# Slot comparisons in groups of eight columns, and five steps moved in the engines' instruction lists

## The chip, the cores and the metric

The kernel runs on one core of a Trainium2 chip. Its five engines (TensorE, VectorE, ScalarE, GpSimd, SyncE; in the profile PE, DVE, ACT, POOL, SP) each work through a list of their own in order and wait for one another by semaphores. The metric is the device time of one execution in microseconds (us). It is given as the median of several runs.

## The reference

One layer: a layer norm, then windowed attention and a mixture of experts on its result, both added to the input. Four sequences of 512 tokens, 128 features, 8 experts of width 512, two experts per token.

```python
xn = _layernorm(x, axis=-1)
out = x + attn(xn) + ffn(xn)

# attn: the key window of a query reaches 32 places to either side
h = jax.nn.relu(x @ nm_w1 + nm_b1)
m = h @ nm_w2 + nm_b2
q, k, v = m @ q_w + q_b, m @ k_w + k_b, m @ v_w + v_b
...
weights = jax.nn.softmax(scores, axis=-1)          # scores of 65 keys, scaled
return jnp.einsum('bsw,bswd->bsd', weights, v_band)

# ffn: a second norm with gamma and beta, then the two best of 8 experts
probs = jax.nn.softmax(xn @ Wr + br, axis=-1)
scores, idx = jax.lax.top_k(probs, K)
# expert: relu(xn @ W1_e + b1_e) @ W2_e + b2_e
c = jnp.einsum('ef,efh->eh', jax.nn.relu(b1), W2) + b2
output = jnp.sum(scores[..., None] * (sel_full - c_sel + c_total), axis=2)
return residual + output
```

## The kernel before, in words

Tokens lie on 128 partitions, 16 tiles of 128 tokens, four tiles to a batch. Every engine's list is written out by hand, so the order in a list is the order of the work, and an instruction that waits holds all that stands behind it on its engine.

**Front.** VectorE takes mean and variance (`norm_stats`), GpSimd the powers (`roots`), VectorE small products of these (`norm_scales`), and ScalarE writes the normalised tiles (`normed`, L667, four tiles a batch). TensorE turns the raw tiles (`turn_x`) for the router (`logits`), then the normalised ones (`turn_xn`), and runs `hidden`, `keys` and `queries` batch by batch; ScalarE copies each result out of PSUM. GpSimd writes the second norm's rows `zrow` from `xn` (L340, one instruction a batch); SyncE stores them in `zd` once `z_ok` and `gate_ok` allow it.

**Routing.** VectorE finds the two best experts of each token (L435 to L454, `mask`). TensorE's `ranks` counts the tokens of each expert ahead of each token. VectorE makes of this each token's place in the sorted list (L474 to L487): `wf`, the window of 128 places, and `rf`, the slot in it. `in_win`, `told` and `in_slot` are one-hot tables of window and slot (L491 to L498); `in_slot` takes 32 instructions, one for each token tile and choice. `tell_places` multiplies them in 32 matmuls, and `told_ps` then says which token belongs in each place: `didx`, `gidx`. The gathers of `xg` on GpSimd (L361, one for each of 32 windows) wait for `gidx`.

**The bias of the values.** `vb_bc` (L527) is added to the values and must be there before `scores(0)`, which waits for `vb_ok`: its sum uses a piece of a PSUM bank that the scores overwrite. In VectorE's list it stands behind the 32 `in_slot` instructions.

**Attention.** On TensorE's list stand `scores(0)`, `keys(3)`, `queries(3)`, `scores(1)`, `tell_places`, the `values`, then `turn_probs`, `attend` and `scores` by turns. On VectorE's list `probs_turned` and `attended` of each batch stand with the experts' small tables between them. One of these tables, `pidx`, says where each row of a result goes; its steps (L570 to L588) are spread over the part from `attended(1)` to behind `probs_turned(3)`.

**Pairs.** 39 pairs of window and expert follow: `first(j)` and `second(j)` on TensorE (eight matmul records each), `relu_step` on VectorE, `relu_last` and the scaled result `ys` on ScalarE. VectorE also adds the constant `csum` in 32 `constant_step`s, over the first 28 pairs. GpSimd scatters each result to `ysel` (L369), behind all gathers and behind `pidx_ok`. Then `ysel` is read back, added and stored.

The lines that set the order around the change, on TensorE and VectorE:

```python
            for u in range(TK):
                ins = v_.tensor_scalar(in_slot[:, u, :], iota_s[:, :], rf[:, u:u + 1], None, ALU.is_equal)
...
            dve.wait_ge(kqb_ok, 1)
            v_.tensor_tensor(vb_bc[:, :], vb_bc[:, :], vb_ps, ALU.add).then_inc(vb_ok, 1)
            maxima(0)
...
                if b == 0:
                    pe.wait_ge(fold_ok, 1)
                    pe.wait_ge(vb_ok, 1)
                    pe.wait_ge(consts, 2)
```

Of the kernel before, what the change touches and what calls it, by code (L numbers as in the profile page):

```python
# [5 lines left out]
def build(nc, x, nm_w1, nm_b1, nm_w2, nm_b2, q_w, q_b, k_w, k_b, v_w, v_b,  # L6
# [38 lines left out]
    GR = 8  # L45
    CSTEPS = 28
# [12 lines left out]
    with ctx:  # L59
# [17 lines left out]
        iota_w = sb("iota_w", [P, NW, TK], f16)  # L77
        told_v = sb("told_v", [P, TK], f16)
        iota_s = sb("iota_s", [P, P], f16)
# [57 lines left out]
        rf = sb("rf", [P, TK])  # L137
        wf = sb("wf", [P, TK], f16)
        in_slot = sb("in_slot", [P, TK, P], f16)
        in_win = sb("in_win", [P, NW, TK], f16)  # L140
        told = sb("told", [P, NW, TK], f16)
# [57 lines left out]
        def tiles(i):  # L199
# [29 lines left out]
        (ident_ok, const_step, consts, iotas, zeros_ok, warm_ok, stat, var_ok, root_ok, post, r2_ok, xn_ok, z_ok,  # L229
# [7 lines left out]
             "ident_ok const_step consts iotas zeros_ok warm_ok stat var_ok root_ok post r2_ok xn_ok z_ok cols_t "  # L237
# [63 lines left out]
        def _(pool):  # L301
# [18 lines left out]
            numbers(iota_s[:, :], [[1, P]])  # L320
            numbers(told_v[:, :], [[1, TK]], TK, -MID)

# [11 lines left out]
            numbers(iota_w[:, :, :], [[1, NW], [0, TK]]).then_inc(iotas, 1)  # L334
            roots(3)

            for b in range(B):
                pool.wait_ge(xn_ok, b + 1)
# [34 lines left out]
        def _(dve):  # L373
# [30 lines left out]
            def norm_scales(b):  # L404
# [6 lines left out]

            norm_stats(0)
# [6 lines left out]
            norm_scales(3)  # L419


            dve.wait_ge(logit_t, 1)
# [9 lines left out]
                             ALU.add).then_inc(lg_ok, 1)  # L432
            dve.wait_ge(lg_ok, 1)
# [30 lines left out]


# [21 lines left out]
            then(v_.tensor_copy(rf[:, :], pos_r[:, :]))  # L487


            with nc.allow_low_precision("whole numbers up to 2048 are exact in float16"):  # L490
                then(v_.tensor_tensor(in_win[:, :, :], iota_w[:, :, :], wf[:, :].unsqueeze(1).to_broadcast([P, NW, TK]),  # L491
                                      ALU.is_equal))
                v_.tensor_tensor(told[:, :, :], in_win[:, :, :], told_v[:, :].unsqueeze(1).to_broadcast([P, NW, TK]),
                                 ALU.mult).then_inc(told_ok, 1)
# [21 lines left out]
            def attended(b):  # L516
# [3 lines left out]
                for i in range(TB):  # L520
# [4 lines left out]
            dve.wait_ge(vb_in, 16)  # L525
            dve.wait_ge(kqb_ok, 1)
            v_.tensor_tensor(vb_bc[:, :], vb_bc[:, :], vb_ps, ALU.add).then_inc(vb_ok, 1)  # L527
# [41 lines left out]

            v_.tensor_tensor(pastn[:, :, :], past[:, :, :], count[:, 0:E - 1].unsqueeze(1).to_broadcast([P, NP, E - 1]),  # L570
                             ALU.mult)
            then(v_.tensor_tensor(pastm[:, :, :], past[:, :, :],
                                  count[:, 1:E].unsqueeze(1).to_broadcast([P, NP, E - 1]), ALU.mult))
            v_.tensor_reduce(lo[:, :], pastn[:, :, :], AX, ALU.add)
            v_.tensor_reduce(hi[:, :], pastm[:, :, :], AX, ALU.add)
            then(v_.scalar_tensor_tensor(place[:, :], ej[:, :], -float(P), iota_l[:, :], ALU.mult, ALU.add))
            probs_turned(2)
            v_.tensor_tensor(under[:, :], place[:, :], lo[:, :], ALU.is_lt)
            v_.scalar_tensor_tensor(over[:, :], hi[:, :], count[:, 0:1], place[:, :], ALU.add, ALU.is_le)
            for e in range(E):  # L580
                last = v_.scalar_tensor_tensor(sel[:, e, :], ej[:, :], float(e), didxp[:, E - 1 - e:E - 1 - e + NP],
                                               ALU.is_equal, ALU.mult)
            then(last)
            attended(2)
            probs_turned(3)
            v_.tensor_reduce(seld[:, :], sel[:, :, :].rearrange("p e j -> p j e"), AX, ALU.add)
            then(v_.tensor_tensor(under[:, :], under[:, :], over[:, :], ALU.add))
            v_.scalar_tensor_tensor(pidx[:, :], under[:, :], NOWHERE, seld[:, :], ALU.mult, ALU.add).then_inc(pidx_ok, 1)  # L588
# [34 lines left out]
            for j in range(NP):  # L623
# [25 lines left out]
        def _(act):  # L649
# [13 lines left out]
            def normed(b):  # L663
                act.wait_ge(post, 2 * b + 1)
                for i in range(TB):
                    t = TB * b + i
                    last = a_.activation(xn[:, t, :], x_sb[:, t, :], ACT.Identity, bias=nmr[:, t:t + 1],  # L667
                                         scale=root[:, b, 0, i:i + 1])
                last.then_inc(xn_ok, 1)
# [25 lines left out]
            for b in range(1, B):  # L695
                x_turned(b)
            normed(0)
            act.wait_ge(cols_t, 2)
# [3 lines left out]
            xn_turned(0)  # L702
            normed(1)
            act.wait_ge(fold_t, 1)
            a_.activation(fold[:, :, :], fold_ps, ACT.Copy).then_inc(fold_ok, 1)
            act.wait_ge(zeros_ok, 2)
            act.wait_ge(cols_ok, 2)
            hidden(0)
            xn_turned(1)
            normed(2)  # L710
            act.wait_ge(kqb_t, 1)
            a_.activation(kqb[:, 0:1], kqb_ps[:, 0:1], ACT.Identity, bias=cols[:, KB:KB + 1])
            a_.activation(kqb[:, 1:2], kqb_ps[:, 1:2], ACT.Identity, bias=cols[:, QB:QB + 1]).then_inc(kqb_ok, 1)
            act.wait_ge(kqb_ok, 1)
# [3 lines left out]
            normed(3)  # L718
# [3 lines left out]
            keys(0)  # L722
            hidden(2)
            xn_turned(3)
            queries(0)
            keys(1)
            hidden(3)
            queries(1)
            act.wait_ge(rel_ok, 1)
            a_.activation(erel[:, :, :], rel[:, :, :], ACT.Exp).then_inc(erel_ok, 1)  # L730
            keys(2)
            queries(2)
            keys(3)
            queries(3)
# [65 lines left out]
        def _(pe):  # L800
# [17 lines left out]
            def turn_xn(b):  # L818
                pe.wait_ge(xn_ok, b + 1)
# [119 lines left out]
            logits(1)  # L939
            logits(2)  # L940
# [5 lines left out]
            turn_xn(0)  # L946
# [3 lines left out]
            pe.wait_ge(w1_in, 16)  # L950
            hidden(0)
# [11 lines left out]
            keys(0)  # L963
            hidden(2)
            turn_xn(3)
            queries(0)
            keys(1)
            hidden(3)
            queries(1)
            ranks()  # L970
# [4 lines left out]
            queries(3)  # L975
            scores(1)
            tell_places()
# [90 lines left out]
```

## Time and profile before

| what | value |
|---|---|
| median of 3 runs | 179.49 us (177.77 to 179.84) |
| the profiled execution's own time | 177.75 us |
| its span, first to last instruction | 175.9 us |
| TensorE, VectorE, ScalarE, GpSimd busy | 137.6, 110.1, 86.8, 92.4 us |
| mean granted TensorE clock | 0.891 of full speed |

The own time holds 1.85 us more than the span. The busy times are sums over stages with different limits; which engine sets the end is seen only in the chain of work that ended last and in the order of time.

### The profile page before, as it was taken

The page shows a single profiled execution, that of the slowest core. Times are in us where ns is not written, and L with a number is a line of the kernel's source. Part 1 is how long each engine was busy: PE and PEld are TensorE (multiplying, and loading weights), DVE is VectorE, ACT ScalarE, POOL GpSimd, SP SyncE. Part 2 cuts the span into 40 slices and gives each one's busy share as a digit, 9 for nine tenths or more (in the row PEclk, how much of TensorE's full clock was granted, in tenths as well). Part 3 has the DMA queues.
Part 4 walks back from the last instruction along what each step waited for, and adds up shares of the span by engine and source line. Part 5 has one row for each costly group of instructions (what it writes and reads, how often), then busy time and mean ns, then how long its engine had stood idle before and what let it go on. Part 6 is the DMA issues. An engine that isn't in the chain of part 4 may idle for free.

```text
span 175.9 us, 3723 instructions
## 1 busy us (share of the span) xinstructions
PE 137.6 (78%) x1029; PEld 123.0 (70%) x1029; DVE 110.1 (63%) x431; ACT 86.8 (49%) x234; POOL 92.4 (53%) x112
## 2 busy tenths in 40 slices
PE   7799792079963999459899999999999999993000
PEld 7785350065953898459799899899989999992000
DVE  6849609931395256752776767667776678891084
ACT  3569983004230157021487677767767766662000
POOL 5894460000199887777777764444554455466000
PEclk9978999657998599786999999999999999999755
DMA  5676005000012712123466555565446556400497
GB/s 153 181 250 234 6 0 242 0 0 0 4 32 40 276 30 61 49 61 100 125 198 192 163 162 160 168 160 179 145 134 168 182 177 167 147 5 30 145 382 203
DMA packets 15726, 22.48 MB, mean 128 GB/s; under 512 B 2573, under 2 KB 7489, under 8 KB 15580
## 3 DMA queue, kind: packets, MB, share of 16 engines
q1 hardware_dynamic: 12568, 16.97, 31.8%
q0 software_dynamic: 2272, 4.24, 7.7%
q10 hardware_dynamic: 868, 1.06, 1.7%
q8 instruction: 9, 0.15, 0.4%
q14 instruction: 9, 0.07, 0.1%
HBM read 18.04 MB, written 4.67 MB: 129 GB/s over the span
## 4 chain that ended last, share of the span: by engine, by line
PE 68%; DVE 9%; issue 8%; DMA 7%; ACT 3%; POOL 1%; ACTq 1%; SPq 1%; POOLq 0%; DVEq 0%
PE bank L1007 22%; PE bank L1019 19%; PE bank L884 5%; DMA qk<-ysel 3%; PE bank L908 3%; DMA x_sb<-in_L_attn_x_dram 3%; PE bank L909 3%; PE bank L833 2%; PE bank L837 2%; PE bank L814 2%; PE bank L922 2%; ACT xn L667 2%; DMA ysel<-tmp,pidx 1%; DVE acc L521 1%; PE bank L828 1%
## 5 line engine op out<-in xcount | busy, mean ns | idle before, releaser
L369 POOL DMA_INDIRECT ysel<-tmp,pidx x39 | 38.3, 983 | 31.3 <-ACT tmp L791 27.9
L595 DVE TENSOR_SCALAR xn<-bank,minb,nmaxb 128x128 f32<-128x128 f32 x117 | 40.9, 405 | 20.8 <-PE bank L1007 20.7
L361 POOL DMA_INDIRECT xg<-zd,gidx x32 | 31.1, 973 | 30.9 <-DVE gidx L533 22.6
L1007 PE MATMUL bank<-xgT,w1c 128*128 (+1 forms) x312 | 42.9, 281 | 3.0 <-issue 2.2
L1007 PEld LDWEIGHTS bank<-xgT,w1c 128*128 128x128 f32 x312 | 38.5, 194 | 4.9 <-issue 4.9
L1019 PE MATMUL bank<-W2s,xn 128*128 x312 | 41.1, 275 | 0.0
L1019 PEld LDWEIGHTS bank<-W2s,xn 128*128 128x128 f32 x312 | 37.9, 192 | 0.2 <-issue 0.2
L757 ACT ACTIVATE xn<-bank,lastb 128x128 f32<-128x128 f32 x39 | 14.3, 367 | 13.9 <-PE bank L1007 12.9
L791 ACT ACTIVATE tmp<-bank,gatep 128x128 f32<-128x128 f32 x39 | 14.3, 367 | 12.1 <-PE bank L1019 7.7
L750 ACT ACTIVATE xgT<-bank,cols 128x128 f32<-128x128 f32 x32 | 14.5, 454 | 9.2 <-PE bank L922 8.5
L884 PE MATMUL bank<-qk 128*128 128x192 f32 x32 | 10.5, 446 | 8.7 <-issue 8.7
L759 ACT ACTIVATE xn<-xn,nmaxb 128x128 f32<-128x128 f32 x39 | 15.7, 402 | 1.3
L884 PEld LDWEIGHTS bank<-qk 128*128 128x128 f32 x32 | 6.8, 261 | 11.4 <-issue 11.0
L616 DVE SCALAR_TENSOR_TENSOR csum<-W2s,rb,csum 128x128 f32<-128x128 f32 x32 | 11.1, 345 | 0.1
L740 ACT ACTIVATE prob<-bank,nmax 128x192 f32<-128x192 f32 x16 | 6.5, 420 | 7.4 <-DVE nmax L503 7.4
L908 PE MATMUL bank<-v,pTa 128*128 128x128 f32 x32 | 7.9, 337 | 2.7 <-DVE pTb L513 2.7
L681 ACT ACTIVATE qk<-bank,kqb 128x512 f32<-128x512 f32 x4 | 2.7, 686 | 14.3 <-PE bank L833 14.3
L922 PE MATMUL bank<-ident,xg 128*128 128x128 f32 x32 | 8.7, 273 | 0.5 <-issue 0.5
L908 PEld LDWEIGHTS bank<-v,pTa 128*128 128x128 f32 x32 | 6.5, 251 | 3.1 <-issue 3.1
L521 DVE SCALAR_TENSOR_TENSOR acc<-bank,pinv,acc 128x128 f32<-128x128 f32 x16 | 4.5, 345 | 6.6 <-PE bank L909 6.6
L644 DVE TENSOR_TENSOR acc<-acc,qk 128x512 f32<-128x512 f32 (+1 forms) x5 | 2.9, 582 | 8.8 <-DMA qk<-ysel 8.7
L503 DVE TENSOR_REDUCE nmax<-bank 128x2 f32<-128x384 f32 x8 | 4.4, 554 | 5.5 <-PE bank L886 5.5
(184 smaller groups left out, 213.3 us busy)
## 6 DMA issues: line engine op xcount, KB each, us to landing
w1c<-in_L_ffn_W_dram SPq DMA_DIRECT2D x39, 256.0 KB
zd<-zrow SPq DMA_DIRECT2D x1, 1040.0 KB, 3.9
x_sb<-in_L_attn_x_dram SPq DMA_DIRECT2D x4, 256.0 KB, 4.0
qk<-ysel SPq DMA_DIRECT2D x4, 256.0 KB, 4.7
qk<-ysel ACTq DMA_DIRECT2D x4, 256.0 KB, 5.1
out_dram<-acc SPq DMA_DIRECT2D x3, 256.0 KB, 2.6
ysel<-tmp,pidx POOLq DMA_INDIRECT x39
xg<-zd,gidx POOLq DMA_INDIRECT x32, 2.5
```

The source lines that it names most:

```text
L361: g.indirect_dma_start(xg[:, i, :], None, zd[:, :], bass.IndirectOffsetOnAxis(ap=gidx[:, i:i + 1], axis=0)).then_inc(xg_in[i], 16)
L369: g.indirect_dma_start(ysel[:, :], bass.IndirectOffsetOnAxis(ap=pidx[:, j:j + 1], axis=0), ys[:, j, :], None, bounds_check=K * N - 1, oob_ ...
L595: last = v_.tensor_scalar(hT[:, j % 4, c, :], h_ps[j % 3][:, c, :], minb[:, c, j:j + 1], nmaxb[:, c, j:j + 1], ALU.add, ALU.max)
L750: a_.activation(xgT[:, w, :], win_ps, ACT.Identity, bias=cols[:, BE:BE + 1], scale=cols[:, GA:GA + 1]).then_inc(xgT_ok, 1)
L757: a_.activation(hT[:, j % 4, FC - 1, :], last_ps[j % 2], ACT.Relu, bias=lastb[:, j:j + 1]).then_inc(g_ok, 1)
L759: a_.activation(hT[:, j % 4, FC - 1, :], hT[:, j % 4, FC - 1, :], ACT.Identity, bias=nmaxb[:, FC - 1, j:j + 1]).then_inc(hl_ok, 1)
L791: a_.activation(ys[:, j, :], y_ps[j % 2], ACT.Copy, scale=gatep[:, bass.ds(j + E - 1 - known[j], 1)]).then_inc(ys_ok, 1)
L884: t_.matmul(s_ps[b % 2][h][:, i % 2, 0:WIN], qT[:, b, i * P:(i + 1) * P], kT[:, b, i * P:i * P + WIN], start=True, stop=False)
L908: t_.matmul(pv_ps[:, i, :], pTa[:, i, :], v[:, b, i, :], start=True, stop=False)
L922: t_.transpose(win_ps, xg[:, w, 0:H], ident[:, :]).then_inc(win_t, 1)
L1007: last = t_.matmul(h_ps[j % 3][:, c, :] if c < FC - 1 else last_ps[j % 2], w1c[:, j % 4, c * P:(c + 1) * P], xgT[:, bass.ds(window_of(j, k ...
L1019: last = t_.matmul(y_ps[j % 2], hT[:, j % 4, c, :], W2s[:, bass.ds(known[j], 1), c, :].rearrange("p o h -> p (o h)"), start=c == 0, stop=c ...
```

## The change

Five things change, and nothing of what is computed.

- **Comparisons in groups.** `in_slot`, `in_win` and `told` are laid out with the token tiles in groups of eight, the eight innermost. `in_slot` takes four instructions of 1024 columns instead of 32 of 128; `rf` becomes float16. A column that TensorE reads of `in_slot` or `told` is now every eighth element. The constant `iota_w` goes, and `iota_s` is eight times as large and made earlier.
- **Bias and gate exponents.** `vb_bc` moves in front of the ranks on VectorE. ScalarE's exponents `erel` move in front of `queries(0)`.
- **Ranks and places.** `ranks` moves in front of `turn_xn(3)` on TensorE, `tell_places` in front of `scores(1)`.
- **The first norm.** The normalised tiles of batches 1 and 2 are written by VectorE instead of ScalarE, and GpSimd writes `zrow` a tile at a time. `turn_xn(0)` moves in front of `logits(2)`, `hidden(0)` in front of the fold, and ScalarE's list is put in the matching order. `norm_scales(3)` moves behind the logits' sum.
- **The pairs' rows.** The steps to `pidx` move out of the attention into the first nine rounds of the loop over pairs, and the 32 `constant_step`s go into rounds 8 to 27.

```diff
-            numbers(iota_s[:, :], [[1, P]])
             numbers(told_v[:, :], [[1, TK]], TK, -MID)
+            numbers(iota_s[:, :, :], [[1, P], [0, UG]]).then_inc(iotas, 1)
...
             roots(2)
-            numbers(iota_w[:, :, :], [[1, NW], [0, TK]]).then_inc(iotas, 1)
             roots(3)
...
-                g.tensor_tensor(zrow[:, of(b), 0:H], xn[:, of(b), :], r2[:, of(b)].unsqueeze(2).to_broadcast([P, TB, H]),
-                                ALU.mult).then_inc(z_ok, 1)
+                for t in range(TB * b, TB * b + TB):
+                    last = g.tensor_tensor(zrow[:, t, 0:H], xn[:, t, :], r2[:, t:t + 1].to_broadcast([P, H]), ALU.mult)
+                last.then_inc(z_ok, 1)
...
+            def normed(b):
+                dve.wait_ge(root_ok, b + 1)
+                for i in range(TB):
+                    t = TB * b + i
+                    last = v_.tensor_scalar(xn[:, t, :], x_sb[:, t, :], mv[:, t, 0:1], root[:, b, 0, i:i + 1],
+                                            ALU.subtract, ALU.mult)
+                last.then_inc(xn_dve, 1)
...
             norm_scales(2)
-            norm_scales(3)
+            normed(1)
+            normed(2)
+            dve.wait_ge(root_ok, B)
...
+            norm_scales(3)
             dve.wait_ge(lg_ok, 1)
...
+            dve.wait_ge(vb_in, 16)
+            dve.wait_ge(kqb_ok, 1)
+            v_.tensor_tensor(vb_bc[:, :], vb_bc[:, :], vb_ps, ALU.add).then_inc(vb_ok, 1)
...
-            for u in range(TK):
-                ins = v_.tensor_scalar(in_slot[:, u, :], iota_s[:, :], rf[:, u:u + 1], None, ALU.is_equal)
-                if u % 8 == 7:
-                    ins.then_inc(in_slot_ok, 1)
+                for i in range(TK // UG):
+                    v_.tensor_tensor(in_slot[:, i, :, :], iota_s[:, :, :],
+                                     rf[:, UG * i:UG * i + UG].unsqueeze(1).to_broadcast([P, P, UG]),
+                                     ALU.is_equal).then_inc(in_slot_ok, 1)
...
-                if j < CSTEPS:
-                    for i in range(E * FC * j // CSTEPS, E * FC * (j + 1) // CSTEPS):
+                pair_rows(j)
+                if CFIRST <= j < CSTEPS:
+                    for i in range(E * FC * (j - CFIRST) // (CSTEPS - CFIRST), E * FC * (j - CFIRST + 1) // (CSTEPS - CFIRST)):
                         constant_step(i)
...
-                for u in range(TK):
-                    if u % 8 == 0:
-                        pe.wait_ge(in_slot_ok, u // 8 + 1)
-                    last = t_.matmul(told_ps, in_slot[:, u, :], told[:, :, u], start=u == 0, stop=u == TK - 1)
+                for i in range(TK // UG):
+                    pe.wait_ge(in_slot_ok, i + 1)
+                    for u in range(UG):
+                        last = t_.matmul(told_ps, in_slot[:, i, :, u], told[:, i, :, u], start=i + u == 0,
+                                         stop=i * UG + u == TK - 1)
...
             hidden(2)
+            ranks()
             turn_xn(3)
-            queries(0)
             keys(1)
+            queries(1)
             hidden(3)
-            queries(1)
-            ranks()
             keys(2)
             queries(2)
             scores(0)
             keys(3)
             queries(3)
+            tell_places()
             scores(1)
-            tell_places()
```

`pair_rows(step)` in the loop holds the old lines L570 to L588, cut into nine pieces with a semaphore count (`rows_step`) between them; the last piece raises `pidx_ok`. On ScalarE `normed(0)` moves in front of `x_turned(2)`, `normed(3)` stands between `kqb` and `hidden(1)`, and `normed(1)` and `normed(2)` are gone.

## Rows read from the trace of the kernel before

**Rows 1.** The page's chain that ended last, by engine.

```profile
PE 68%; DVE 9%; issue 8%; DMA 7%; ACT 3%; POOL 1%; ACTq 1%; SPq 1%; POOLq 0%; DVEq 0%
```

**Rows 2.** Busy time by stretch: length, PE, PEld, DVE, ACT, POOL, clock, DMA share, GB/s.

```profile
36.30:40.00 3.70, 3.64 (x13) 2.99 (x14) 0.56 (x1) 0.00 (x0) 0.00 (x0) 0.50 0.00 0
42.80:46.20 3.40, 3.40 (x46) 3.14 (x44) 0.00 (x0) 2.30 (x9) 0.00 (x0) 1.00 0.00 0
72.70:76.20 3.50, 3.42 (x16) 3.45 (x17) 1.22 (x11) 0.00 (x0) 2.59 (x4) 0.52 0.20 53
106.00:160.00 54.00, 53.33 (x465) 51.93 (x463) 39.70 (x129) 37.40 (x101) 27.21 (x28) 1.00 0.49 147
```

**Rows 3.** The chain in order of time, front to values: start, length, what.

```profile
16.43 1.53 ACT xn L667 x4
...
25.29 0.54 PE bank L858 x16
...
26.79 0.86 PE bank L837 x2
27.65 8.71 issue
36.36 0.98 PE bank L884 x2
...
40.06 1.76 PE bank L833 x2
...
42.80 0.33 PE bank L884 x2
...
44.52 1.82 PE bank L868 x32
46.34 0.96 PE bank L846 x8
```

**Rows 4.** VectorE in order of time: start, length, instruction, count [idle before].

```profile
13.32 0.99 DVE L406 SCALAR_TENSOR_TENSOR nmr<-mv,root 128x4 f32<-128x4 f32 x1 [2.29 <-POOL root L325]
...
20.46 0.29 DVE L454 TENSOR_TENSOR mask<-oh 128x128 bf16<-128x128 f32 x1
26.18 0.29 DVE L458 TENSOR_REDUCE esum<-erel 128x16 f32<-128x128 f32 x1 [5.43 <-ACT erel L730]
...
27.00 0.16 DVE L474 COPY count<-bank 128x8 f32<-128x8 f32 x1
...
29.44 0.69 DVE L491 TENSOR_TENSOR in_win<-iota_w,wf 128x1024 f16<-128x1024 f16 x1
...
30.78 5.29 DVE L496 TENSOR_SCALAR in_slot<-iota_s,rf 128x128 f16<-128x128 f16 x32
35.98 0.28 DVE L527 TENSOR_TENSOR vb_bc<-vb_bc,bank 128x128 f32<-128x128 f32 x1
...
81.27 1.05 DVE L595 TENSOR_SCALAR xn<-bank,minb,nmaxb 128x128 f32<-128x128 f32 x3 [2.02 <-PE bank L1007]
```

**Rows 5.** The chain in order of time, second and third batch's attention.

```profile
67.29 0.22 PE bank L908 x2
...
69.21 1.13 DVE acc L521 x4
70.34 0.35 DVE pastn L570
...
72.00 0.69 DVE pTb L513
...
72.78 0.77 PE bank L908 x2
...
76.52 1.13 DVE acc L521 x4
```

**Rows 6.** GpSimd in order of time: one product, and the first scatter.

```profile
14.76 1.04 POOL L340 TENSOR_TENSOR zrow<-xn,r 128x512 f32<-128x512 f32 x1 [0.47 <-ACT xn L667]
...
93.46 1.03 POOL L369 DMA_INDIRECT ysel<-tmp,pidx  x1 [0.30 <-issue]
```

More of the change, by code:

```diff
@@ L567, in _ @@
             attended(1)
[L570 to L576, printed above, removed]
@@ L577, in _ @@
-            probs_turned(2)
[L578 to L583, printed above, removed]
+            probs_turned(2)
             attended(2)
@@ L585, in _, with pair_rows @@
             probs_turned(3)
-            v_.tensor_reduce(seld[:, :], sel[:, :, :].rearrange("p e j -> p j e"), AX, ALU.add)
-            then(v_.tensor_tensor(under[:, :], under[:, :], over[:, :], ALU.add))
-            v_.scalar_tensor_tensor(pidx[:, :], under[:, :], NOWHERE, seld[:, :], ALU.mult, ALU.add).then_inc(pidx_ok, 1)
+            def pair_rows(step):
+                if step == 0:
+                    v_.tensor_tensor(pastn[:, :, :], past[:, :, :],
+                                     count[:, 0:E - 1].unsqueeze(1).to_broadcast([P, NP, E - 1]), ALU.mult).then_inc(rows_step, 1)
+                elif step == 1:
+                    v_.tensor_tensor(pastm[:, :, :], past[:, :, :],
+                                     count[:, 1:E].unsqueeze(1).to_broadcast([P, NP, E - 1]), ALU.mult).then_inc(rows_step, 1)
+                elif step == 2:
+                    dve.wait_ge(rows_step, 1)
+                    v_.tensor_reduce(lo[:, :], pastn[:, :, :], AX, ALU.add).then_inc(rows_step, 1)
+                elif step == 3:
+                    dve.wait_ge(rows_step, 2)
+                    v_.tensor_reduce(hi[:, :], pastm[:, :, :], AX, ALU.add)
+                    v_.scalar_tensor_tensor(place[:, :], ej[:, :], -float(P), iota_l[:, :], ALU.mult,
+                                            ALU.add).then_inc(rows_step, 1)
+                elif step == 4:
+                    dve.wait_ge(rows_step, 4)
+                    v_.tensor_tensor(under[:, :], place[:, :], lo[:, :], ALU.is_lt)
+                    v_.scalar_tensor_tensor(over[:, :], hi[:, :], count[:, 0:1], place[:, :], ALU.add,
+                                            ALU.is_le).then_inc(rows_step, 1)
+                elif step in (5, 6):
+                    for e in range(E // 2 * (step - 5), E // 2 * (step - 4)):
+                        last = v_.scalar_tensor_tensor(sel[:, e, :], ej[:, :], float(e),
+                                                       didxp[:, E - 1 - e:E - 1 - e + NP], ALU.is_equal, ALU.mult)
+                    last.then_inc(rows_step, 1)
+                elif step == 7:
+                    dve.wait_ge(rows_step, 7)
+                    v_.tensor_reduce(seld[:, :], sel[:, :, :].rearrange("p e j -> p j e"), AX, ALU.add)
+                    v_.tensor_tensor(under[:, :], under[:, :], over[:, :], ALU.add).then_inc(rows_step, 1)
+                elif step == 8:
+                    dve.wait_ge(rows_step, 8)
+                    v_.scalar_tensor_tensor(pidx[:, :], under[:, :], NOWHERE, seld[:, :], ALU.mult,
+                                            ALU.add).then_inc(pidx_ok, 1)
@@ L668, in normed @@
                                          scale=root[:, b, 0, i:i + 1])
-                last.then_inc(xn_ok, 1)
+                last.then_inc(xn_act, 1)
             def xn_turned(b):
@@ L694, in _ @@
             a_.activation(wgc[:, :], wgc_ps, ACT.Copy).then_inc(wgc_ok, 1)
-            for b in range(1, B):
-                x_turned(b)
+            x_turned(1)
             normed(0)
+            x_turned(2)
+            x_turned(3)
+            xn_turned(0)
             act.wait_ge(cols_t, 2)
@@ L722, in _ @@
             keys(0)
+            act.wait_ge(rel_ok, 1)
+            a_.activation(erel[:, :, :], rel[:, :, :], ACT.Exp).then_inc(erel_ok, 1)
+            queries(0)
             hidden(2)
             xn_turned(3)
-            queries(0)
             keys(1)
+            queries(1)
             hidden(3)
-            queries(1)
[L729 to L734, printed above, removed]
+            for b in (2, 3):
+                keys(b)
+                queries(b)
             def exps(b):
@@ L939, in _ @@
             logits(1)
+            turn_xn(0)
             logits(2)
@@ L945, in _ @@
             t_.transpose(w2T_ps, w2_sb[:, :], ident[:, :]).then_inc(w2T_t, 1)
-            turn_xn(0)
+            pe.wait_ge(w1_in, 16)
+            hidden(0)
             pe.wait_ge(w2T_ok, 1)
```

48 lines of the change are left out of this document (22 added, 26 removed).

## The prediction

> **What bounds the kernel now.** I read the page's chain of work that ended last first: TensorE has 68% of it, and 8% is "issue", time in which TensorE waited for nothing that the profile names [rows 1]. Next I read the busy times by stretch. From 106 us on TensorE is busy 53.33 of 54.00 us at a granted clock of 1.00, that is 2.4 GHz [rows 2]. The loop over pairs is TensorE's own work and the change leaves its matmuls alone, so time can only come from an earlier start of that loop. Hence the third view, the chain in order of time ahead of it. It shows one hole of 8.71 us from 27.65 us on [rows 3]. VectorE's list says what it is: the `in_slot` comparisons run from 30.78 for 5.29 us, the bias behind them ends at 35.98 + 0.28 = 36.26, and `scores(0)` starts at 36.36 [rows 3, 4]. So TensorE waits for `vb_ok`. Behind the hole TensorE runs at a clock of 0.50, 1.2 GHz, and is at 1.00 again when `scores(1)` begins [rows 2]. The reader should see two smaller things too: ScalarE's `xn` lies on the chain in the front [rows 3], and between `attended(1)` and `pTb` of batch 2 small VectorE steps stand on it [rows 5].
>
> **The change part by part.** The sum is made against the profiled execution's own 177.75 us.
>
> *Bias ahead of the ranks.* The hole goes whole if the bias is early. VectorE waited 5.43 us for `erel` before `esum` [rows 4]; `erel` and the ranks both come earlier now, so the bias stands before the count, which was at 27.00 and comes near 22 us (below). That is ahead of `scores(0)`: 8.71 us gained. What is late next is TensorE's own list, whose `queries(2)` ended at 27.65.
>
> *The same work at the full clock.* Without the hole I take the clock to stay at 1.00, as it was where `scores(1)` followed work without a gap. `scores(0)` took 36.36 to 40.06, 3.70 us; `scores(1)`, the same matmuls, 42.80 to 44.52, 1.72 us: 1.98 gained. `keys(3)` and `queries(3)` took 40.06 to 42.80, 2.74 us, and at full clock one such step takes 0.86: 2.74 - 1.72 = 1.02 gained [rows 3].
>
> *The first norm.* On the chain ScalarE's four tiles cost 1.53 us [rows 3]. Two of the four batches leave ScalarE, so between `hidden(0)` and `keys(0)` its list has one batch to write instead of two. At best that frees 1.53, at worst nothing (then the matmuls are the bound); I take the middle, 0.8. The eight tiles on VectorE have no row: the nearest are a comparison from SBUF, 5.29/32 = 0.17 us, and a two-scalar step from PSUM, 1.05/3 = 0.35 [rows 4], so 1.3 to 2.8 us, nearer the former since both sides lie in SBUF. They fall where VectorE idled 2.29 us for the fourth root [rows 4]; if this cover is gone, the mask is late, a rival below. GpSimd's products a tile at a time cost 0.26 us each pro rata of 1.04, perhaps twice that with the fixed part: 4.2 to 8.3 us for all 16 [rows 6]. GpSimd's list behind them holds the score masks (`consts`), needed at `scores(0)`, and SyncE's store of `zd`, needed by the gathers; two batches start earlier than before, so I cost this at nothing. It should also shorten the kind of wait in which VectorE's `nmr` of four columns took 0.99 us beside such a product [rows 4, 6]; nothing of that is in the sum.
>
> *Ranks and places.* With the ranks ahead of `turn_xn(3)`, `keys(1)`, `queries(1)` and `hidden(3)`, they pass three steps of 0.86 and a smaller one, some 3.2 us: 25.29 - 3.2 - 0.8 = 21.3. Queued behind this new wait for the mask is all of TensorE's list. The mask ended at 20.75 [rows 3, 4], so no wait is expected. Count follows at 21.9, and the tables from it to the start of `in_slot` take 30.78 - 27.00 = 3.78, to 25.7. Four comparisons of 1024 columns at the 0.69 of `in_win` [rows 4] take 2.8 instead of 5.29: ready at 28.5. TensorE reaches `scores(0)` at 27.65 - 0.8 = 26.85 and `tell_places` 2 x 1.72 later, at 30.3. So the saving in the comparisons themselves is hidden, worth nothing. Were inner runs of eight at half the speed, all six tables would take 0.69 more each, 4.1 us: ready at 32.6, of which about 0.9 shows. `tell_places` before `scores(1)` gives the gathers an earlier start, but the values wait for both; no gain there.
>
> *Reading every eighth column.* `tell_places` took 1.82 us for 32 matmuls, 57 ns each, with stationary columns side by side [rows 3]. No row has them apart. The nearest dearer row is a float32 load and matmul, 0.96/8 = 120 ns, which would add 2.0 us on the chain; the moving side already read every 32nd element. I take 0, since the load need not grow with the step, and keep 0 to 2.0. The Trainium skill speaks against this edit: "Advanced Engine Details and Errata", section "SBUF Cachelines", says that reads run at full speed only while neighbouring reads hit the same 16-byte line, and eight float16 are just such a line. No row here shows a penalty or its absence for stationary columns; by the rule the sum would lose up to the same 2.0 us.
>
> *From the values to `attended(1)`.* The order is as before and so are the lengths: `values(0)` moves from 46.34 to 46.34 - 8.71 - 0.8 - 1.98 - 1.02 = 33.8.
>
> *The pairs' rows out of the attention.* `attended(1)` ended and `pastn` began at 70.34; `pTb` of batch 2 began at 72.00 [rows 5]. Its transposes were done by then, so 1.66 us go. `attend(2)`, from 72.78 to the read at 76.52, took 3.74 us at a clock of 0.52; `attend(1)`, from 67.29 to 69.21, took 1.92 [rows 2, 5]. With a wait 1.66 shorter ahead of it I take it at full clock: 1.82 gained, and 0 if the clock falls all the same. In the loop the moved steps cost nothing: a pair takes (160 - 81.27)/39 = 2.02 us there, VectorE's own steps 1.05 [rows 2, 4]. In rounds 8 to 27 there are 1.6 constant steps a round of about 0.35, to 1.6 us. Only a round with two of them and the gates comes to some 2.1, and `relu_step` runs two pairs ahead.
>
> *Sum.* 8.71 + 1.98 + 1.02 + 0.8 + 1.66 + 1.82 = 15.99, so an own time of 177.75 - 16.0 = 161.8. The median of the runs, 179.49, stood 1.7 us above this execution, the lowest run equal to it. I put the new median halfway, 0.8 above the sum: **162.6 us**.
>
> **The rivals.**
>
> *The clock stays low.* The gains of 1.98, 1.02 and 1.82 need 2.4 GHz. Waits of TensorE remain ahead of `attend(2)`, and a new order might lower the clock earlier. Without these three, 4.8 us: 167.4. For it: [rows 2] show a low clock after every long wait. Against: the waits ahead of these steps shrink or vanish.
>
> *Strided columns are dear*, the mechanism of the 120 ns above: 2.0 us, 164.6.
>
> *A new wait at the ranks.* If the eight tiles do not hide, or the two-input steps behind the logits each wait for a GpSimd product, the mask comes at 20.75 + 1.6 = 22.4 instead of before 21.3, and all of TensorE behind it is 1.1 late: 163.7. Against: the idle 2.29 us [rows 4].
>
> *Slower: the scatters become the bound.* `pidx` now comes in round 8, behind `relu_step(10)`, at 81.27 - 16 + 10 x 2.02 = 85.5, say 86; the 39 scatters cannot start before, where the first stood at 93.46 behind the gathers, which come some 14 us earlier now. At the 1.03 + 0.30 of the first [rows 6] they take 52 us, to 138, before TensorE's last work at 160 - 16 = 144. They bind from (144 - 86)/39 = 1.49 us each, and make the kernel slower by 2% from (160 + 3.6 - 86)/39 = 1.99 each: 183 or more. For it speaks only the backlog of ten results at once beside the weights' transfers.
>
> *The change does not do what it says*: something else holds `scores(0)` near 36 us, the masks from GpSimd or a bias late because of `erel`, and only the 1.66 and part of 1.82 are left: about 177.
>
> **How the numbers follow.** Forecast (160 to 165) 0.55, low clock 0.17, strided columns 0.12, wait at the ranks 0.08, no effect 0.04, scatters 0.03, and 0.01 for anything beyond. The range takes in the strided columns and the low clock, and the spread of 0.8 to 1.7 between executions: up to 168.5. Down it takes the front's other 0.7 and one more step of 1.8 us that gets its clock back, such as the last `attend`, whose wait is like that of `attend(2)`: 161.8 - 2.5, near 159. Outside stay some 0.15. Two per cent, 3.6 us, is about what this measurement can tell from no change. Faster by more: 0.55 + 0.17 + 0.12 + 0.08 + 0.01 = 0.93; within: 0.04; slower: 0.03.
>
> **What would show it.** In the profile after: no "issue" piece of several microseconds ahead of `scores(0)`, which starts near 27 us with matmuls of full length only; a granted clock of 1.00 from there to the values; `values(0)` near 34; `tell_places` of 1.8 us if the columns are free, near 3.8 if not; four `in_slot` records of 0.69; `pTb` of batch 2 right behind `attended(1)` and `attend(2)` below 2 us; scatters that start near 86 and have caught up before 140; the loop as long as before. The prediction is wrong if a new idle piece stands ahead of `ranks` or `scores(0)`, if the clock drops in the front, or if the last scatter follows TensorE's end by more than now.

## The result and the profile after

| | before | after |
|---|---|---|
| median of 4 runs each, us | 179.67 (177.77 to 180.31) | **163.4** (162.12 to 165.01) |
| profiled execution, its own time, us | 177.75 | 162.12 |
| its span, us | 175.9 | 160.3 |

The ratio is 0.9093, 95% interval 0.9007 to 0.9179: faster by 9%. The forecast was 162.6 us, with a range from 159.0 to 168.5. Executions of one kernel lie up to 8 us apart, in part because TensorE takes half-rate durations over the front of some of them (in the profiled one of `groups_of_four` 0.95 us instead of 0.49 for the turn of four tiles, at a granted clock of 1.00); ratios hold only those within 1.5% of the kernel's shortest, medians and ranges all.

The page's chain that ended last, by engine, after the change. "Issue" was 8% [rows 1].

```profile
PE 76%; DVE 10%; DMA 5%; issue 3%; ACT 2%; POOL 1%; ACTq 1%; POOLq 0%; DVEq 0%
```

The chain of the changed kernel in order of time: start, length, what. L918 is `scores` (L884 before), L901 `tell_places` (L868), L879 `values` (L846), L942 `attend` (L908), L1041 `first` (L1007).

```profile
18.51 1.53 ACT xn L702 x4
...
23.36 0.54 PE bank L891 x16
...
28.69 0.33 PE bank L918 x2
...
30.41 0.89 PE bank L866 x2
...
32.15 2.02 PE bank L901 x32
34.18 0.38 PE bank L918 x2
...
35.95 0.93 PE bank L879 x8
...
58.24 1.13 DVE acc L540 x4
59.37 0.60 DVE pTb L532
...
60.05 0.46 PE bank L942 x2
...
62.22 1.13 DVE acc L540 x4
...
65.03 1.13 PE bank L1041 x8
...
70.80 0.89 PE bank L1053 x8
```

The hole of 8.71 us is gone; `scores(0)` starts at 28.69 instead of 36.36, the values at 35.95 instead of 46.34 [rows 3]. `pTb` stands directly behind `acc` of the batch before; `pastn` and its kind no longer lie between [rows 5]. The windows of the changed kernel, columns as in [rows 2], give the clock of the main stretches.

```profile
9.90:16.60 6.70, 6.70 (x25) 5.24 (x24) 6.38 (x43) 1.67 (x4) 6.54 (x14) 0.50 0.89 315
28.60:32.10 3.50, 3.50 (x20) 2.24 (x19) 2.55 (x5) 1.37 (x2) 0.00 (x0) 1.00 0.01 2
46.00:50.00 4.00, 4.00 (x18) 3.61 (x18) 0.77 (x2) 0.60 (x1) 3.64 (x5) 0.50 0.83 280
60.00:62.20 2.20, 2.15 (x19) 2.18 (x20) 0.04 (x1) 0.00 (x0) 1.60 (x2) 1.00 0.23 61
90.00:143.00 53.00, 52.59 (x462) 51.52 (x461) 42.54 (x137) 37.11 (x101) 34.53 (x36) 1.00 0.55 158
```

`scores(0)` and `attend(2)` now run at 1.00, 2.4 GHz, where they ran at 0.50 and 0.52 [rows 2]. The first line shows 6.7 us at 0.50, 1.2 GHz, in the front. The kernel before has such a stretch there too, but of 3.3 us only:

```profile
11.40:14.70 3.30, 3.30 (x9) 1.87 (x8) 1.34 (x5) 2.49 (x8) 2.89 (x3) 0.51 1.03 369
```

VectorE's list of the changed kernel, start, length, instruction, count [idle before], shows whether its part is hidden.

```profile
10.90 2.69 DVE L417 TENSOR_SCALAR xn<-x_sb,mv,root 128x128 f32<-128x128 f32 x8
...
14.32 0.36 DVE L407 SCALAR_TENSOR_TENSOR nmr<-mv,root 128x4 f32<-128x4 f32 x1
...
19.56 0.29 DVE L466 TENSOR_TENSOR mask<-oh 128x128 bf16<-128x128 f32 x1
...
23.32 0.28 DVE L479 TENSOR_TENSOR vb_bc<-vb_bc,bank 128x128 f32<-128x128 f32 x1
...
27.73 2.49 DVE L515 TENSOR_TENSOR in_slot<-iota_s,rf 128x1024 f16<-128x1024 f16 x4
```

The bias is there at 23.6, five microseconds ahead of `scores(0)`. The comparisons end at 30.2 and `tell_places` begins at 32.15: they are hidden. GpSimd's list of the changed kernel, in order of time: the products by the tile, the first scatter, and the first that waits for its result again.

```profile
12.29 4.57 POOL L341 TENSOR_TENSOR zrow<-xn,r 128x128 f32<-128x128 f32 x12
...
88.45 1.02 POOL L370 DMA_INDIRECT ysel<-tmp,pidx  x1 [7.83 <-ACT tmp L824]
...
120.52 0.98 POOL L370 DMA_INDIRECT ysel<-tmp,pidx  x1 [0.92 <-ACT tmp L824]
```

The scatters start 5 us earlier than before [rows 6], 1.29 us apart, and have worked off their backlog at about 119 us.

Where the 175.9 - 160.3 = 15.6 us came from, as differences of starts in the two chains: 10.39 up to the values, 0.58 from there to `acc` of `attended(1)` (69.21 - 46.34 against 58.24 - 35.95), 1.66 from that to `pTb`, 1.67 from `pTb` to the next `acc` (4.52 against 2.85), 1.72 from that `acc` to the first `second`, and -0.42 for loop and tail.

### The profile page after: what moved, and what is told of

Same layout as the page of the kernel before. It is cut to its first block, busy times and chain, and to the rows that moved or that the text cites. A ratio compares the mean times of both kernels' runs of the same rounds, so it can differ in the third digit from the quotient of the medians.

```text
span 160.3 us, 3705 instructions
## 1 busy us (share of the span) xinstructions
PE 132.6 (83%) x1029; PEld 120.5 (75%) x1029; DVE 109.6 (68%) x411; ACT 83.9 (52%) x226; POOL 94.7 (59%) x123
## 3 DMA queue, kind: packets, MB, share of 16 engines
q10 hardware_dynamic: 868, 1.06, 1.8%
## 4 chain that ended last, share of the span: by engine, by line
PE 76%; DVE 10%; DMA 5%; issue 3%; ACT 2%; POOL 1%; ACTq 1%; POOLq 0%; DVEq 0%
PE bank L1041 23%; PE bank L1053 20%; DMA qk<-ysel 4%; PE bank L918 4%; PE bank L847 3%; PE bank L942 2%; PE bank L870 2%; PE bank L943 2%; PE bank L861 2%; PE bank L956 2%; PE bank L841 2%; PE bank L960 2%; PE bank L866 2%; DVE acc L540 1%; DMA ysel<-tmp,pidx 1%
## 5 line engine op out<-in xcount | busy, mean ns | idle before, releaser
L1041 PE MATMUL bank<-xgT,w1c 128*128 (+1 forms) x312 | 42.1, 278 | 2.6 <-issue 2.0
L1041 PEld LDWEIGHTS bank<-xgT,w1c 128*128 128x128 f32 x312 | 37.9, 192 | 4.3 <-issue 4.1
L918 PE MATMUL bank<-qk 128*128 128x192 f32 x32 | 8.2, 369 | 0.0
L341 POOL TENSOR_TENSOR zrow<-xn,r 128x128 f32<-128x128 f32 x16 | 6.0, 411 | 3.3 <-ACT xn L702 3.3
L942 PE MATMUL bank<-v,pTa 128*128 128x128 f32 x32 | 6.3, 278 | 1.0 <-DVE pTb L532 1.0
L779 ACT ACTIVATE pTa<-bank 128x512 f32<-128x512 f32 x4 | 2.4, 594 | 8.9 <-PE bank L933 8.9
L326 POOL TENSOR_TENSOR root<-var,expo 128x8 f32<-128x8 f32 x4 | 6.6, 1649 | 0.4 <-DVE var L402 0.2
L918 PEld LDWEIGHTS bank<-qk 128*128 128x128 f32 x32 | 5.6, 217 | 1.5 <-issue 0.8
```

The source lines that it names most:

```text
L918: t_.matmul(s_ps[b % 2][h][:, i % 2, 0:WIN], qT[:, b, i * P:(i + 1) * P], kT[:, b, i * P:i * P + WIN], start=True, stop=False)
L1041: last = t_.matmul(h_ps[j % 3][:, c, :] if c < FC - 1 else last_ps[j % 2], w1c[:, j % 4, c * P:(c + 1) * P], xgT[:, bass.ds(window_of(j, k ...
```

## The experiments

The first eight runs answer to parts of the change; the other four to questions that came up on the way.

**The bias alone** (`bias_alone`): the kernel before with one edit.

```diff
             v_.scalar_tensor_tensor(gsum[:, :], erel[:, :, 1], 1.0, zrow[:, :, G0], ALU.add, ALU.mult).then_inc(gate_ok, 1)
+            dve.wait_ge(vb_in, 16)
+            dve.wait_ge(kqb_ok, 1)
+            v_.tensor_tensor(vb_bc[:, :], vb_bc[:, :], vb_ps, ALU.add).then_inc(vb_ok, 1)
...
-            dve.wait_ge(vb_in, 16)
-            dve.wait_ge(kqb_ok, 1)
-            v_.tensor_tensor(vb_bc[:, :], vb_bc[:, :], vb_ps, ALU.add).then_inc(vb_ok, 1)
             maxima(0)
```

> The kernel before with one edit: the sum for vb_bc stands behind the gates and ahead of the count on VectorE; everything else as before. Theory (the hole is the wait for the bias): scores(0) starts near 27.7 us without a hole and at the full clock; the 32 comparisons still end near 36, so now tell_places, behind scores(1), waits for them, and values(0) starts near 36.6 instead of 46.34: 9.8 us less, 170. Rival (it is the comparisons that hold TensorE, so that the hole only moves): under 3 us less, 177 or more.

Measured: 169.85 us (168.23 to 173.46, 4 runs) beside 179.36 (174.68 to 179.69, 7 runs) for the kernel before. The medians are 9.5 us apart, the shortest runs 6.5, the spans of the two profiles 9.5 (166.4 and 175.9). TensorE's list has `scores(0)` (L885) at 27.53 and `keys(3)` (L834) 1.72 us later, so without the hole and at the full clock. A start in such a list lies some 0.16 us ahead of the one in the chain.

```profile
27.53 0.49 PE L885 MATMUL bank<-qk 128*128 128x192 f32 x2
...
29.25 1.05 PE L834 MATMUL bank<-tmp,fold 128*128 128x512 f32 x2
```

The hole was this one wait, and the rival falls. The chain shows what comes late next: without the earlier ranks, `tell_places` (L869 here) waits for the comparisons.

```profile
31.09 5.21 DVE in_slot L500 x32
36.31 0.05 issue
36.35 0.62 PE bank L869 x8
36.97 5.97 PE bank L847 x28
```

**The pair rows alone** (`rows_alone`): the kernel before, with the steps of `pidx` as `pair_rows(j)` in the loop and the constant steps from round 8 on, as in the change.

```diff
-            v_.tensor_tensor(pastn[:, :, :], past[:, :, :], count[:, 0:E - 1].unsqueeze(1).to_broadcast([P, NP, E - 1]),
...
+                pair_rows(j)
+                if CFIRST <= j < CSTEPS:
```

> The kernel before with one edit: the steps to pidx in the loop over pairs and the constant steps in rounds 8 to 27. Theory: pTb of batch 2 starts right behind attended(1), 1.66 us less, and attend(2) runs at the full clock, 1.8 us less; if first(0) and the last attend run at the full clock too, 1.6 more. So 3.5 to 5.1 us less, 174.6 to 176.2. Rival (the steps lay in time that TensorE would have waited anyway, or the clock falls all the same): 0 to 1.7 us less, 178 to 179.7.

Measured: 175.06 us (172.62 to 176.54), 4.3 below the median of the kernel before; the shortest runs are 2.1 apart. In the profiles, the way from `acc` of `attended(1)` to the first `second` takes 12.64 us (72.53 to 85.17) instead of 17.61 (69.21 to 86.82), 4.97 less. `attend(2)` (L929) takes 74.34 to 76.50, 2.16 us: the shorter wait gives it its clock back. In `bias_alone`, where the rows' steps stay in the attention, it still takes 0.43 us for two matmuls instead of 0.22. The chain's lines:

```profile
72.53 1.12 DVE acc L522 x4
73.65 0.60 DVE pTb L514
74.34 0.46 PE bank L929 x2
...
76.50 1.13 DVE acc L522 x4
...
79.31 1.13 PE bank L1028 x8
```

The `first(0)` behind it takes 1.13 instead of the 1.90 of before. That is a gain of 0.77 which the prediction had not counted. It comes with this part of the change, but not with this part alone: `bias_alone` has 1.13 there as well, behind an `attend(2)` at half rate.

```profile
71.30 1.13 PE bank L1008 x8
```

**The comparisons column by column** (`slots_by_column`): the changed kernel with 32 comparisons into contiguous columns.

```diff
-                for i in range(TK // UG):
-                    v_.tensor_tensor(in_slot[:, i, :, :], iota_s[:, :, :],
-                                     rf[:, UG * i:UG * i + UG].unsqueeze(1).to_broadcast([P, P, UG]),
-                                     ALU.is_equal).then_inc(in_slot_ok, 1)
+            for u in range(TK):
+                ins = v_.tensor_scalar(in_slot[:, u, :], iota_1[:, :], rf[:, u:u + 1], None, ALU.is_equal)
+                if u % 8 == 7:
+                    ins.then_inc(in_slot_ok, 1)
```

> The changed kernel with in_slot made by 32 comparisons of 128 columns again, each token tile's columns side by side; order of all steps as changed. Theory of the prediction: the comparisons end near 33.0 instead of 30.2, and tell_places, which starts at 32.2, hardly waits: the time stays at 163.4 within 0.8. Rival (the grouped comparisons bring the gain): up to 2.8 us more, 166.2. If every eighth column is dearer to load, tell_places falls from 2.02 to 1.82 us as long as it doesn't wait.

Measured: 162.77 us (160.12 to 164.95). The comparisons take 5.29 us again, from 28.26 on; `tell_places` starts at 32.70 and hardly waits, as expected, and the whole takes no longer: the edit that the change is named after is worth nothing that shows.

**The first norm as before** (`first_norm_back`): the changed kernel with ScalarE writing all four batches, GpSimd's products by the batch, and the lists of that part in the old order, with the turn of xn(0) behind the logits.

```diff
-            normed(1)
-            normed(2)
...
+            norm_scales(3)
...
-            turn_xn(0)
             logits(2)
             logits(3)
...
+            turn_xn(0)
```

> The changed kernel with the first norm as before: all four batches normalised by ScalarE, zrow a batch at a time, turn_xn(0) behind the logits, the fold ahead of hidden(0), norm_scales(3) in its old place. Theory of the prediction: this part was worth 0.8 us, so 164.2. Rival, from the trace after (scores(0) at 28.7 there and not at 26.9, with a granted clock of 0.50 from 10 to 16 us): the part costs up to 1 us, so 162.4 without it, and the clock falls only after 11 us as in the kernel before.

Measured: 163.96 us (160.87 to 169.22). The range is too wide to tell the two, and the profiled execution is the longest one, with half-rate durations in its front, so that its `scores(0)` at 33.53 can't be set beside the 28.69.

**The turn behind the logits** (`turn_behind_logits`): the changed kernel with one step moved back on TensorE's list.

```diff
-            turn_xn(0)
             logits(2)
             logits(3)
+            turn_xn(0)
```

> The changed kernel with one edit: turn_xn(0) stands behind logits(3) on TensorE again. Theory (the short wait for the normalised tiles between the logits makes the clock fall a microsecond and a half early): the granted clock falls after 11 us, the 16 logit products take 1.7 instead of 3.2 us and scores(0) starts 0.5 to 1.5 us earlier: 162 to 163. Rival (when the clock falls has to do with the thin logit products whatever their order): 163.4 to 164, the low stretch as long as in the changed kernel.

Measured: 163.31 us (160.5 to 164.51), ratio 0.9142 (0.9033 to 0.9251). No gain in the median. But the profiled execution had its low clock for 3.3 us only, from 11.9, and `scores(0)` at 27.39 in its chain. Hence two more runs.

**The changed kernel again, and the turn behind again** (`changed_again`, `turn_behind_again`): both kernels unaltered, on one chip.

> The changed kernel, unaltered, for a second profiled execution. Question: does the low granted clock that the first one shows from 9.9 to 16.6 us, and with it the late start of scores(0) at 28.69, belong to this order of TensorE's list, or to that execution? Theory (the order, since the turn of xn(0) waits ahead of the last logits): low clock again for 6 to 7 us from about 10 us, scores(0) at 28.3 to 29.1. Rival (the execution): a spell of another length, 3 to 8 us, and scores(0) up to 1.5 us earlier or later.

> The changed kernel with the turn of xn(0) behind the last logits, unaltered from turn_behind_logits, for a second profiled execution and more times beside the changed kernel's on the same chip. Theory (the order): low clock again for about 3 us, scores(0) at 27.0 to 27.5, the median 1 to 1.5 us below the changed kernel's. Rival (the execution): spells of 3 to 8 us in both kernels, and medians within 0.7 us of one another.

Measured: 162.83 us (162.09 to 164.85) and 163.09 (160.4 to 166.05); ratios 0.9205 (0.8872 to 0.9538) and 0.9224 (0.8856 to 0.9591). The chain of the first, then of the second. L847 is `logits`, L855 the turn of a normalised tile.

```profile
9.59 0.63 PE bank L855 x4
10.22 2.72 PE bank L847 x16
...
28.78 0.33 PE bank L918 x2
```

```profile
9.18 1.95 PE bank L847 x16
11.13 0.79 PE bank L855 x4
...
27.09 0.33 PE bank L918 x2
```

In the profiles the order decides: `scores(0)` at 28.69 and 28.78 with the turn ahead of `logits(2)`, at 27.39 and 27.09 behind it, and spans of 160.3 and 160.4 against 158.7 and 158.6. Other profiles agree. With the turn ahead, `pidx_late` and `told_in_rows` below have 6.7 us at 0.50 in the front, as the changed kernel's two profiles have, and `slots_by_column` has 10.1; with the turn behind, the two profiles of that kernel, the kernel before and `bias_alone` have 3.3. In the medians the order does not show; there the rival's "within 0.7 us" holds. Taken with the first runs of the two kernels, the lowest are 162.09 and 160.4, the medians 163.35 and 163.09 of eight each. And single executions go against the order: with the turn behind two took 162.13 and 162.17, like the changed kernel's shortest, and `slots_by_column`, with the turn ahead, had one of 160.12. So the order costs some 1.6 us in executions like the profiled ones, and what it costs over all of them stays open.

**`pidx` eight rounds later** (`pidx_late`): the changed kernel, to make the scatters bind.

```diff
-                pair_rows(j)
+                pair_rows(j - 8)
```

> The changed kernel with the steps to pidx eight rounds later in the loop over pairs. Theory (the scatters start at pidx and follow one another at 1.29 us until they have caught up): pidx comes 16 us later, near 104.6, the 39 scatters end near 155 instead of behind TensorE's last product at 145.3, so 10 us more: 173. Rival (the scatters go faster once they are backed up, or the end has nothing to do with them): 163.4.

Measured: 170.03 us (169.95 to 170.11), ratio 0.9495 (0.938 to 0.9609), 6.6 above the changed kernel. The scatters start at 104.37, and from there their 1.29 us each is on the chain to its end:

```profile
152.44 0.98 POOL ysel L370
153.73 2.25 DMA ysel<-tmp,pidx
...
156.88 5.97 DMA qk<-ysel
```

The last transfer starts at 153.73 instead of 145.32, 8.4 later; the reading back takes 5.97 instead of 6.55. That makes the 7.8 between the spans, 168.1 and 160.3. The expectation had the mechanism, and with 10 us some 2 too much.

**Groups of four** (`groups_of_four`): the changed kernel with another group.

```diff
-    UG = 8
+    UG = 4
```

> The changed kernel with groups of four columns instead of eight. Theory (a column that is every eighth element costs the load 63 ns instead of 57): with every fourth, two neighbouring reads share 16 bytes and tell_places falls from 2.02 to 1.82 us; the comparisons take eight instructions of 512 columns, some 0.3 us more in all, hidden; 163.2. Rival (the 0.2 us came from elsewhere): tell_places stays at 2.0 us.

Measured: 164.88 us (163.84 to 165.91), ratio 0.9207 (0.9078 to 0.9336), not below the changed kernel. But `tell_places` alone nearly halves, as the group of its line and the chain show:

```profile
L901 PEld LDWEIGHTS bank<-told,in_slot 128*128 128x128 f16 x32 | 1.2, 117 | 0.6 <-issue 0.6
...
35.07 1.05 PE bank L901 x32
```

**The told columns in rows** (`told_in_rows`): the changed kernel, with the moving operand contiguous and the stationary one at its step of 16 bytes; a single execution.

```diff
-        told = sb("told", [P, TK // UG, NW, UG], f16)
+        told = sb("told", [P, TK // UG, UG, NW], f16)
...
-                v_.tensor_tensor(told[:, :, :, :], in_win[:, :, :, :],
+                v_.tensor_tensor(told[:, :, :, :].rearrange("p g u w -> p g w u"), in_win[:, :, :, :],
...
-                        last = t_.matmul(told_ps, in_slot[:, i, :, u], told[:, i, :, u], start=i + u == 0,
+                        last = t_.matmul(told_ps, in_slot[:, i, :, u], told[:, i, u, :], start=i + u == 0,
```

> The changed kernel, where the told columns are written so that TensorE's moving operand lies contiguous (32 numbers in a row for each matmul), while its stationary operand still takes every eighth number of the comparisons. Theory: the step of the moving operand sets the time of a told matmul (57 ns at a step of 64 bytes in the kernel before, 60 at 16 bytes with a contiguous stationary operand, 63 at 16 and 16, 33 at 8 and 8), so 32 of them take about 33 ns each, 1.05 us together, and not 2.02. Rival: the step of the stationary operand alone is enough to keep them at about 60 ns, 1.9 to 2.0 us together. DVE's write of the told columns in another order: 0.69 us as in_win's, or up to 1.4 if its strided writes are dear. The whole stays at the changed kernel's 163.4 us less about 1 by theory, which one look cannot tell.

Measured: 166.85 us. My theory falls: a contiguous moving side does not free the matmuls. The first line is the line's group, the second a window at full clock (17 matmuls in 1.00 us, 59 ns each), the third the write of `told`.

```profile
L901 PEld LDWEIGHTS bank<-told,in_slot 128*128 128x128 f16 x32 | 2.3, 165 | 1.2 <-DVE told L511 1.1
...
33.00:34.00 1.00, 1.00 (x17) 0.97 (x16) 1.00 (x3) 0.00 (x0) 0.00 (x0) 1.00 0.00 0
...
L511 DVE TENSOR_TENSOR told<-in_win,told_v 128x1024 f16<-128x1024 f16 x1 | 4.7, 4676 | 0.0
```

Put together, the 32 matmuls of `tell_places` by the steps of their operands:

| kernel | moving step, bytes | stationary step, bytes | weight load, ns | from matmul to matmul, ns |
|---|---|---|---|---|
| before | 64 | 2 | 113 | 57 |
| `slots_by_column` | 16 | 2 | 115 | 60 |
| `told_in_rows` | 2 | 16 | 165 | 59 |
| after | 16 | 16 | 155 | 63 |
| `groups_of_four` | 8 | 8 | 117 | 33 |

The last column holds a matmul together with its weight load. Other profiles at the changed kernel's steps give 60 to 65 ns there (`tell_places` of 1.93 us in `changed_again`, 2.08 in both with the turn behind). So a step of 16 bytes or more on either side is enough, and that it costs more on both is not shown. No run has both sides contiguous.

**The tables ahead of the first probabilities** (`tables_early`): the changed kernel still has TensorE waiting 4.83 us for `oh`, before `pair_biases`, and its clock falls to 0.50 there (46 to 50 us above). Here the steps from `start_i` to `oh8` stand behind `maxima(0)`.

```diff
             maxima(0)
+            then(v_.tensor_copy(start_i[:, :], start[:, :]))
+            then(v_.tensor_scalar(start_w[:, :], start_i[:, :], 7, None, ALU.logical_shift_right))
+            then(v_.tensor_tensor(first_j[:, :], start_w[:, :], iota_e[:, :], ALU.add))
...
-            then(v_.tensor_copy(start_i[:, :], start[:, :]))
```

> The changed kernel with the experts' small tables (start_i to oh8) moved on VectorE from between the values to behind maxima(0), where VectorE waits 3.07 us for told_t. In the trace after, TensorE waits 4.83 us for oh8 ahead of pair_biases, and the clock is at 0.50 behind it. Theory (the seven table steps set that wait): pair_biases follows the values without a wait, turn_probs(0) starts when the last value sum is done, about 5 us earlier, and the half-clock stretch behind it goes, 2 to 3 us more: 155 to 158. Rival (the value sums themselves, or gidx made later, take the place of the tables): 161 to 163.

Measured: **155.17 us** (152.97 to 159.03, 6 runs), ratio 0.8665 (0.8559 to 0.877). It beats both kernels. The chain has no half-rate piece between values and scores any more (0.33 and 0.35 a pair of matmuls, where the changed kernel took 0.64 and 0.69); the next one stands at `first(0)` and the last `attend`, with 0.43 for two matmuls instead of 0.22:

```profile
44.13 0.61 DVE v L571
44.74 0.14 issue
44.88 0.30 PE bank L931
...
45.94 0.33 PE bank L917 x2
```

**Three edits together** (`together`): `tables_early`, the turn behind the logits and groups of four in one kernel, no other line.

> The changed kernel with three edits of the runs so far together: the tables of places ahead of the first probabilities (tables_early, 155.2 us), the turn of xn(0) behind the last logits (turn_behind_logits, no resolved gain, low clock 3.2 us instead of 6.7), and groups of four (groups_of_four, told matmuls 1.05 us instead of 2.02). If the gains add: 155.2 less 1.0 for the told matmuls, less 0 to 1.5 for the front, 152.7 to 154.2 us. Rival: what is saved before the values is taken back by the wait for didx and the tables, since DVE, not TensorE, then sets the first attended products: 155 us again.

Measured: 157.36 us (153.45 to 158.61, 8 runs), ratio 0.8687 (0.8608 to 0.8767). That is the ratio of `tables_early` within either interval: the two smaller edits add nothing that shows in the times. The profiles do not bear out the rival's reason, though. `values(0)` comes 0.64 earlier than in `tables_early` (38.49 against 39.13), and `scores(2)` 0.65 earlier (45.29 against the 45.94 above), so what is saved ahead of the values is kept behind them. It is the 0.96 of `tell_places` (1.06 against 2.02) less 0.28 in the front (`scores(0)` at 32.16 against 31.88, both with half-rate durations there), and less than the intervals, 1.4 to 1.9 us to either side, can tell.

```profile
38.49 0.93 PE bank L878 x8
...
45.29 0.33 PE bank L917 x2
```

## Why the prediction was right, point by point

**The hole** went whole, 8.71 as forecast, and `bias_alone` shows the bias to be its cause.

**The same work at the full clock.** `scores(0)` takes 28.69 to 30.41, 1.72: 1.98 gained as forecast. `keys(3)` and `queries(3)` take 1.74: 1.00 against 1.02.

**The first norm** is the term that failed: 0.8 forecast, with 0 as its worst, and a loss of 1.04 measured (`scores(0)` at 28.69; before, without the hole, 27.65). The prediction costed ScalarE's batch but not the moved turn of xn(0). Ahead of `logits(2)` it holds them back until xn(0) is written. The clock falls at 9.8 instead of 11.2 and comes back at 16.6 instead of 14.6, and these logits run in that stretch: 3.21 us against 1.95 in `turn_behind_again`. With the turn behind them the front gains 0.26 and 0.56 (27.39 and 27.09 against 27.65), inside the forecast's 0 to 1.53. What the profiles with the turn ahead share is the longer low stretch and not its early start: in `slots_by_column` the clock fell only at 11.2, these logits took 2.05 us, and `scores(0)` still came at 29.23, since the clock was back only at 21.5. Why the stretch is longer with this order was not tried. The prediction had itself named a clock that drops in the front as a sign of being wrong; its rows of the clock begin at 36.30 us, so it had not read that the clock of the kernel before drops in the front too. On ScalarE the split did what it was for: one batch of `xn` lies on the chain, 1.53 us at 18.51, where there were two, at 16.43 and 19.83. The eight tiles on VectorE cost 2.69 us, 0.34 each, the dear end of the bounds and not the cheap one that I took; they are hidden all the same, since `nmr` behind the roots waits no longer and the mask ends at 19.85, before 20.75.

**Ranks and places.** No new wait for the mask: the ranks run at 23.36, and the mask is there 3.5 us ahead of them. They were forecast for 21.3. Of the 2.06 us between, 1.84 are the front's (0.8 not gained and 1.04 lost); where the rest comes from was not tried. The comparisons are hidden by 1.9 us (30.2 to 32.15), as forecast, and `slots_by_column` confirms that they are worth nothing.

**Every eighth column**: 0 forecast, -0.20 measured (2.02 against 1.82; -0.11 in `changed_again`). The bound of 2.0 was far off, because the price had been paid before on the other side. The table shows both sides at a step of 8 bytes at 33 ns, and 57 to 63 where either side has 16 or more, whatever the other does. The Trainium skill's rule, "Advanced Engine Details and Errata", section "SBUF Cachelines", lets reads run at full performance when there are at least two hits on a 16-byte line; two float16 at a step of 8 bytes are that, one at 16 is not. The table agrees.

**The pairs' rows**: 1.66 forecast and measured. **`attend(2)` at full clock**: 1.82 forecast, 1.57 measured (3.74 to 2.17), plus 0.10 in `pTb`; its first two matmuls still take 0.46 instead of 0.22, though the granted clock reads 1.00 there.

**What the sum left out.** `first(0)` and the last `attend` get the full clock too, 1.72 us up to the first `second`; 1.13 against 1.90 of `first(0)` shows it, in `rows_alone` and `bias_alone` as well. The prediction had this only as the lower end of its range. Another 0.58 lie between values and `attended(1)`; which part gave them was not tried. Together 2.30, against what fell short: 1.84 in the front, 0.25 at the told matmuls and `scores(1)`, 0.42 in loop and tail, 0.17 elsewhere. So the sum, 15.99, and the measured 15.6 agree partly because errors cancelled: that the forecast lies so near the result is in part luck.

**The scatters** start at 88.45 (forecast 86) and never bind at 1.29 us each, below the 1.49 from which they would. `pidx_late` shows that the rival was a real one: from 104.4 on the limit is (143.4 - 104.4)/39 = 1.0 us, and the kernel pays.

**The median** was put 0.8 above the profiled execution; it stands 1.3 above it.

## What to carry to other kernels

First look for an "issue" piece on the bound engine and for the small instruction on another list that it waits for: here one addition of 0.28 us held 8.71, and the clock behind the hole was worth another 3.0. Cost every moved step by what it makes wait on its own list too, even where it is short: in the profiled executions a turn of four tiles moved two steps ahead took back more than the new split of the norm gave. When a wait is shortened, sum the half-rate work behind it as far as the clock's row reaches, and then look for the next such wait: the one before `pair_biases` was worth 8 us more.

## What the runs showed of the hardware

- In `tell_places` a float16 matmul of 128 by 32 with its weight load took 33 ns when both operands were read at steps of 8 bytes, and 57 to 65 ns when either was read at 16 or 64. Weight loads show only the stationary side: 113 to 117 ns at steps up to 8 bytes, 151 to 165 at 16.
- VectorE wrote 1024 float16 on each partition in 4.68 us when neighbouring results lay 64 bytes apart, and in 0.69 when they lay side by side.
- A float32 `tensor_scalar` of 128 columns with two scalars from SBUF took 0.34 us there, twice the 0.17 of the float16 comparison with one.
- GpSimd's product of one tile took some 0.4 us (4.57 us for 12), a product of four tiles 1.04 [rows 6].
